# Small-head attentions: the weighting of a step lags by two steps and stands ahead of the third score tile

### What is the reference?

```python
x = x + _L0_attn_ref(_layernorm(x), ...)                     # state-space block
qh, kh, vh = heads of layernorm(x) @ wq.T + bq, ctx @ wk.T + bk, ctx @ wv.T + bv
logits = jnp.einsum('bhqd,bhkd->bhqk', qh, kh) * DEPTH ** -0.5
weights = jax.nn.softmax(logits, axis=-1)
out = jnp.einsum('bhqk,bhkd->bhqd', weights, vh)
x = x + (out.transpose(0, 2, 1, 3).reshape(b, -1, 256) @ wo.T + bo)   # ca
x = x + _L0_ffn_ref(...)
x = x + _L1_attn_ref(...)                                    # aa: same form, own keys
x = x + _L1_xattn_ref(...)
x = x + _L1_ffn_ref(...)
```

### What was edited?

The weighting of a step is done two steps later instead of one, `pr` has three slots of four tiles instead of two, and in every step the weighting moves from behind score tile 3 to a place between score tiles 1 and 2, behind the early max pair, the projection and the turns. In steps 0 and 2 of `ca` the second max pair moves from behind the weighting to behind score tile 2. On ScalarE the copy of a unit's output stays in step 1 of the next unit, but moves from ahead of its exponentials to behind the second.

```diff
@@ -1629,6 +1629,7 @@
 
 
     AHEAD, FIRST = 6, 3
+    LAG, SLOTS = 2, 3
     OUT, TURN, BACK = 0, 2, 3
     PAIRS = {8: (2, 2, 2, 2, 2, 2, 2, 2), 4: (1, 3, 1, 3)}[KT]
     CATCH_UP = {8: (1, 1, 1, 0, 0, 0, 0, 0), 4: (1, 0, 2, 0)}[KT]
@@ -1655,8 +1656,6 @@
         pairs = [j for j in range(first, first + PAIRS[kt]) if j < MP * UNITS]
         if PAIRS[kt] == 1:
             return [], pairs, []
-        if PAIRS[kt] == 2 and kt in (OUT, TURN):
-            return pairs[0:1], [], pairs[1:2]
         return pairs[0:1], pairs[1:2], pairs[2:]
 
     s_turns, m_turns = Turns(S_BANKS), Turns(2)
@@ -1683,7 +1682,7 @@
     with ExitStack() as ctx:
         pool_ = Pools(nc, ctx, tag)
         w_o, qs, ks, vs = loads.w_o, loads.qs, loads.ks, loads.vs
-        pr = pool_.sb("pr", [P, 4, 2, T])
+        pr = pool_.sb("pr", [P, SLOTS, 2, 2, T])
         mx = pool_.sb("mx", [P, 2, NT, GH, HALVES])
         neg = pool_.sb("neg", [P, NT, 32])
         turned_neg = pool_.sb("turned_neg", [P, 32, NT])
@@ -1775,14 +1774,16 @@
                     out = score_bank("tile", GH * (unit * KT + kt) + h)
                     pe.matmul(out, ks[rows, u, r, kt * P:(kt + 1) * P], qs[rows, u, r, :], start=True, stop=True).then_inc(s_ready, 1)
 
-                def weigh(unit, u, kt):
-
+                def weigh(step):
+
+                    unit, kt = step // KT, step % KT
+                    u = unit % GROUPS
                     if kt == 0:
                         pe.wait_ge(ot_done, unit)
                         pe.wait_ge(values_loaded[u], VALUE_LOADS * (unit // GROUPS + 1))
-                    pe.wait_ge(p_done, GH * (unit * KT + kt + 1))
+                    pe.wait_ge(p_done, GH * (step + 1))
                     for h in range(GH):
-                        last = pe.matmul(o_ps[32 * h:32 * h + 32, :], vs[:, u, kt, h, :], pr[:, 2 * (kt % 2) + h // 2, h % 2, :],
+                        last = pe.matmul(o_ps[32 * h:32 * h + 32, :], vs[:, u, kt, h, :], pr[:, step % SLOTS, h // 2, h % 2, :],
                                          start=(kt == 0), stop=(kt == KT - 1))
                     last.then_inc(pv_done, 1)
 
@@ -1835,17 +1836,17 @@
                                 turn_back(n)
                             else:
                                 project(n)
+                        step = unit * KT + kt
+                        if step >= LAG:
+                            weigh(step - LAG)
                         scores(unit, u, kt, 2)
                         for j in late:
                             max_pair(j)
                         scores(unit, u, kt, 3)
-                        if kt > 0:
-                            weigh(unit, u, kt - 1)
-                        elif unit > 0:
-                            weigh(unit - 1, (u - 1) % GROUPS, KT - 1)
                         for j in behind:
                             max_pair(j)
-                weigh(UNITS - 1, GROUPS - 1, KT - 1)
+                for step in range(UNITS * KT - LAG, UNITS * KT):
+                    weigh(step)
                 turn(UNITS - 1)
                 turn_back(UNITS // 2 - 1)
                 for n in range(UNITS - GROUPS - 1, UNITS):
@@ -1868,20 +1869,20 @@
                 def weight(unit, kt, h):
                     n = GH * (unit * KT + kt) + h
                     act.wait_ge(s_ready, n + 1)
-                    act.activation(pr[:, 2 * (kt % 2) + h // 2, h % 2, :], s_ps[:, s_turns.bank("tile", n), :], ACT.Exp,
+                    act.activation(pr[:, (unit * KT + kt) % SLOTS, h // 2, h % 2, :], s_ps[:, s_turns.bank("tile", n), :], ACT.Exp,
                                    scale=scale).then_inc(p_done, 1)
 
                 act.wait_ge(neg_turned, 1)
                 shift_row(act, 0, 1)
                 for unit in range(UNITS):
                     for kt in range(KT):
-                        if kt == 1 and unit > 0:
-                            keep_output(unit - 1)
-                        if unit * KT + kt > 1:
-
-                            act.wait_ge(pv_done, unit * KT + kt - 1)
+                        if unit * KT + kt >= SLOTS:
+
+                            act.wait_ge(pv_done, unit * KT + kt - SLOTS + 1)
                         weight(unit, kt, 0)
                         weight(unit, kt, 1)
+                        if kt == LAG - 1 and unit > 0:
+                            keep_output(unit - 1)
                         for kind, n in after(unit, kt):
                             if kind == "back":
                                 keep_back(n)
```

### Where does the old version spend its time?

How to read it: one execution, slowest core, us unless ns; L and a number is a source line. 1 busy time by engine, 2 the same in 40 slices (tenths; PEclk the granted TensorE clock), 3 DMA queues, 4 the chain that set the end, 5 groups by cost and what they waited for, 6 DMA issues and landing times. The chain is left out here.

```text
span 5187.8 us, 71148 instructions
## 1 busy us (share of the span) xinstructions
PE 4826.5 (93%) x23995; PEld 2643.1 (51%) x24010; DVE 3645.6 (70%) x6559; ACT 2944.7 (57%) x6256; POOL 2639.4 (51%) x1567
## 2 busy tenths in 40 slices
PE   6899997899999898899879999999999999999976
PEld 5555555344444487344445555555555555555533
DVE  8666666788888587788656666666676666666658
ACT  5677773477777654567534444444544444454457
POOL 5555554200000251530147878777787878777740
PEclk9999998799999999799989999999999999999989
DMA  6566667432222005432454333333334333343300
GB/s 219 194 232 239 232 231 237 133 88 71 74 74 69 12 1 184 124 92 82 155 142 98 80 95 88 88 90 85 96 80 98 86 90 90 86 97 78 90 17 29
DMA packets 344186, 576.28 MB, mean 111 GB/s; under 512 B 49120, under 2 KB 142368, under 8 KB 342800
## 3 DMA queue, kind: packets, MB, share of 16 engines
q1 hardware_dynamic: 341616, 567.53, 38.1%
q10 hardware_dynamic: 2208, 4.20, 0.2%
HBM read 335.54 MB, written 201.85 MB: 104 GB/s over the span
## 5 line engine op out<-in xcount | busy, mean ns | idle before, releaser
L3005 POOL TENSOR_TENSOR la_acc<-la_acc,la_pr 128x1024 f32<-128x1024 f32 x704 | 1696.6, 2410 | 491.9 <-ACT la_pr L2964 456.5
L2964 ACT ACTIVATE la_pr<-la_s_ps 128x512 f32<-128x512 f32 x1536 | 794.1, 603 | 972.4 <-PE la_s_ps L2813 970.3
L2820 PE MATMUL la_o_ps<-la_pr,lw_vf 128*64 128x512 f32 x3072 | 743.9, 605 | 0.0
L2812 PE MATMUL la_s_ps<-la_q_hl,lw_k_hh 128*128 128x512 f32 x1536 | 691.8, 450 | 1.8 <-ACT la_q_hs L2940 1.4
L1909 DVE TENSOR_REDUCE ca_mx<-ca_m_ps 128x2 f32<-128x1024 f32 x512 | 600.7, 1217 | 118.5 <-PE ca_m_ps L1769 118.5
L1871 ACT ACTIVATE ca_pr<-ca_s_ps 128x512 f32<-128x512 f32 x1024 | 542.0, 600 | 205.4 <-PE ca_s_ps L1776 202.1
L3026 DVE TENSOR_REDUCE la_mx<-la_m_ps 128x2 f32<-128x1024 f32 x384 | 462.9, 1205 | 212.0 <-PE la_m_ps L2795 203.8
L2813 PE MATMUL la_s_ps<-la_q_hs,lw_k_l 65*128 65x512 f32 x1536 | 608.3, 396 | 0.0
L3026 DVE TENSOR_REDUCE la_mx<-la_misc 128x2 f32<-128x1024 f32 x384 | 465.8, 1213 | 1.3 <-PE la_misc L2795 1.3
L2812 PEld LDWEIGHTS la_s_ps<-la_q_hl,lw_k_hh 128*128 128x128 f32 x1536 | 290.0, 189 | 243.2 <-ACT la_pr L2964 103.8
L2820 PEld LDWEIGHTS la_o_ps<-la_pr,lw_vf 128*64 128x64 f32 x3072 | 186.3, 136 | 346.4 <-issue 227.8
(11 more groups left out here) (414 smaller groups left out, 8980.3 us busy)
## 6 DMA issues: line engine op xcount, KB each, us to landing
lw_k_hh<-scratch_k_high SPq DMA_DIRECT2D x128, 512.0 KB, 6.5
scratch_k_high<-sc_k_high SPq DMA_DIRECT2D x128, 256.0 KB, 2.6
scratch_k_low<-sc_k_low SPq DMA_DIRECT2D x128, 256.0 KB, 2.8
lw_w_parts<-scratch_w_parts SPq DMA_DIRECT2D x64, 512.0 KB, 6.1
lw_k_l<-scratch_k_low SPq DMA_DIRECT2D x64, 512.0 KB, 8.4
lw_vf<-scratch_xv SPq DMA_DIRECT2D x64, 512.0 KB, 4.1
cl_ks<-scratch_k_rows SPq DMA_DIRECT2D x384, 64.0 KB, 2.8
scratch_vaug<-sc_v SPq DMA_DIRECT2D x16, 1024.0 KB, 4.4
```

The costliest lines, as they stand in the source:

```text
L2812: pe.matmul(s_ps[:, bank, :], k_hh[:, par, h, keys], q_hl[:, par, h, :], start=True, stop=False)
L2820: last = pe.matmul(o_ps[XD * h:XD * h + XD, :], vf[:, par, st, XD * h:XD * h + XD], pr[:, st % LAG, h, :], start=(st == 0), stop=(st == XT ...
L2964: act.activation(pr[:, st % LAG, h, :], s_ps[:, (2 * st + h) % 3, :], ACT.Exp, scale=scale).then_inc(p_done, 1)
L3005: pool.tensor_tensor(total, total, exps, ALU.add).then_inc(acc_done, 1)
```

### How long did it take before?

| | us |
|---|---|
| time, median | 5189.7 |
| span of the profiled execution | 5187.8 |
| PE / VectorE / ScalarE / GpSimd busy | 4826.5 / 3645.6 / 2944.7 / 2639.4 |
| `ca`: first and last exponential start at | 988.3, 1756.2 |
| `aa`: first and last exponential start at | 2105.3, 2531.8 |
| stretch 1180 to 1360 of `ca` (180 long): PE / VectorE / ScalarE busy | 172.44 / 150.78 / 132.97 |
| stretch 1540 to 1750 of `ca` (210 long): PE / VectorE / ScalarE busy | 197.99 / 158.99 / 155.71 |

### What was predicted before the run?

The prediction took a loop through one score bank, not a full engine, to bound plain cross-attention steps. With 32 us lost in the cross-attention and 12 us gained in the self-attention, it forecast 5209 us, range 5165 to 5245.

### Did it help?

Run time went up by 0.84%.

The changed kernel takes 5236.7 us (median of 4 runs, 5227.6 to 5247.8), 47 us more than before: ratio 1.0084, interval 1.0064 to 1.0103. It is slower by over 0.3%, inside the forecast range and above the forecast of 5209 us.

A forecast was written before the change was run, and what follows sets the result against it.

The forecast's parts named there:

- The change turns the loop through a score bank and does not open it, and the longer lag removes no wait: Plain cross-attention steps: still four score tiles per weighting and three banks; exponentials of the step before were already finished.
- The early pair costs 0.24 us in a plain step, 2.9 in all: Plain cross-attention steps: the early max pair, before in idle time, now stands behind the waiting tile; 2.66 becomes about 2.9 us.
- The forecast's other way: Early max pair hides beside tile 1: plain steps stay 2.67, special steps save about 0.9 a unit in both stages; near 5140 us.
- VectorE's waits in steps 0 to 3 go, and only 0.85 for a projection and 0.55 for a turn remain: Special steps: VectorE, fed behind tile 2, causes no waits; projection and turn stay on the loop, plus some 0.35 us.
- The cross-attention loses 32 us: Cross-attention: a unit goes from 24.0 to 24.95 us, given as 1.0 x 32 = 32 us lost.
- The self-attention gains 12 us: Self-attention: a unit goes from 13.3 to 12.9 us, two steps at 2.9, two at 2.66 with projection and turn, plus 0.35.

### Why the prediction had the direction right and the size low

The main cause of the 47 us: with three score banks and four score tiles from one weighting to the next, one tile in every step waits for an exponential, and what TensorE does or waits for between that tile and the next weighting adds to the step. Before, that was nothing (the waiting tile was the last, 0.42 us ahead of the weighting); the change put the early max pair, the projection and the turns there. Plain steps of the cross-attention went from 2.67 to 2.85 us, and its steps with a projection or a turn grew by 1.0 each; its steps 1 and 3, which gained up to 0.89, did not make up for it. With the early max pair alone moved out of the gap again, in the cross-attention only, plain steps took 2.61, the stage went from 799 to 758 us (768 before the change), and the kernel from 1.0084 to 1.0025 of the time before. With VectorE's work on the maxima halved, in the self-attention only, the kernel took 1.0036 of the time before. (The same stage with the same order differs by 5 to 6 us between runs.)

- **The change turns the loop through a score bank and does not open it, and the longer lag removes no wait: right for plain steps.** With the lag of two and the third slot alone the kernel took 1.0015 (1.0003 to 1.0026) of the time before; with the new place and the old lag it took 1.0118, with the same 2.85 us a plain step.
- **The early pair costs 0.24 us in a plain step, 2.9 in all: right in kind, a little high.** The gap from the waiting tile to the weighting grew from 0.42 to 0.67 us, but the loop now starts with a tile that goes alone, whose exponential starts 0.54 after it and not 0.59, and the step is 2.85. The forecast's other way, in which the pair hides beside tile 1 and plain steps stay at 2.67, is excluded by the 0.67 and by the 2.61 without the pair. (That way ends at 5132 us by its own 0.9 us in 64 units, not at 5140.) The pair's 0.24 was close to the 0.25 measured, though the forecast does not show how it comes from two starts 0.34 apart. The Trainium skill, in TensorE: Matmul & The Clock Gate, Part 3, The mechanism, says that a weight load overlaps matmuls in flight only when its row group differs; the changed kernel's trace agrees for the pair's first load, which begins at 1424.65 beside tile 1, loaded at 1424.64 on other rows. Both loads of the pair end by 1425.06, ahead of tile 1's modelled end at 1425.15, although the second uses tile 1's own rows, so the trace does not bear out the "only".
- **VectorE's waits in steps 0 to 3 go, and only 0.85 for a projection and 0.55 for a turn remain: this is the step that failed.** Steps 1 and 3 of the cross-attention did fall, from 3.73 to 2.84 us. But in the changed kernel the projection lengthened its step by 4.18 - 2.85 = 1.33 us and the turn by 3.70 - 2.85 = 0.85: from tile 1 to the projection's load it is 0.94 us and from there to the weighting 1.06, where without one tile 1 and the weighting are 0.67 apart, so 0.27 is waiting for a max bank (0.23 by the matmul's own row) and 1.06, not 0.85, the projection itself; of the turn 0.59 is its own, the rest waiting for a bank and the copy of the output. The kernel before has the same 1.06 from its projection's load to the next load, so the 0.85 was too low from the start. The waits are for VectorE: with the early pair taken out of the gap, steps 0 and 2 of the cross-attention stayed at 4.18 and 3.71 us, as the projection's wait for VectorE grew from 0.23 to 0.47 and the turn waited 0.38.
- **The cross-attention loses 32 us: measured 31.3, by luck, as errors offset each other.** Plain steps were taken too long (2.9 against 2.85) and steps 0 and 2 too short (3.75 and 3.45 against 4.18 and 3.70), every unit was given a projection, which 27 of the 32 have, and the forecast's own terms, 24.95 less 24.0, come to 30 us and not 32.
- **The self-attention gains 12 us: wrong, it lost 9.4.** (Without rounding, the forecast's terms give 15.) The forecast put its steps 0 and 2 at 2.66 plus projection or turn, 3.51 and 3.21; they take 4.18 and 3.70, as projection and turn wait 0.48 and 0.38 us for VectorE. With VectorE's maxima there taken over half the keys, and TensorE's and ScalarE's work unchanged, these steps took 3.66 and 3.29, the stage 415.5 us in place of 435.9, and the kernel 1.0036 of the time before. These 20 us, within the 5 or 6 us between runs, are nearly all of the 21 by which the stage missed its forecast, and most of the 28 by which the forecast loss of 19 us was too small.

What stays open: what the lag alone does to the two stages (780.1 against 767.8 us in the cross-attention, 420.9 against 426.5 in the self-attention), the small gain of the lag of two at the new place, and what moving the pair from behind the weighting gives by itself. A fourth score bank, which might take the wait itself away, was not tried.

### What carries over to other kernels?

When an engine works in order and one instruction in each round waits for a buffer, find that instruction first, and price each position by whether it lies ahead of it (in its idle time, free) or between it and the instruction that closes the round (on the loop, in full, unless a wait for another engine already covers it). A move that changes which instruction waits changes which neighbours are free: here 0.25 us of max pair passed from free to paid in the plain steps, and the waits of projection and turn on VectorE became part of the loop; in steps 0 and 2 those waits covered the pair, and taking it out shortened neither. The same gap repeated in every round was the sign of this loop. The Trainium skill, Perfetto Trace Analysis, section Identifying Performance Opportunities, says that a bubble that repeats can mean too few buffers for the next tile, and the trace agrees as far as it goes, with 0.65 us at tile 1 in every plain step and three score banks; no run had a fourth.

### What did the runs show of the hardware that was not expected?

Waits of a microsecond and less, added to a stage that had run at TensorE's full clock, went with a fall of that clock. In the run that put the first max pair behind tile 2 and the others behind tile 3 in both stages (5351.7 us), the self-attention had two max banks for three pairs in quick succession, and TensorE waited 0.96 us for VectorE twice in a unit and once more before each turn (0.97) and projection (0.37); the granted clock of that stretch fell from 1.00 to 0.82 (windows of the changed kernel, then of that one: stretch, its length, busy us of PE, PEld, DVE, ACT and POOL, granted clock, DMA share, GB/s).

```profile
2150.00:2500.00 350.00, 316.63 (x1876) 145.93 (x1875) 278.33 (x332) 230.73 (x448) 105.52 (x74) 1.00 0.31 89
```

```profile
2150.00:2500.00 350.00, 286.42 (x1374) 120.78 (x1372) 203.69 (x244) 172.18 (x326) 75.08 (x54) 0.82 0.22 62
```

A weighting took 1.94 us in the stretch 2412.3 to 2417.8, whose granted clock is 0.69, and 1.06 in the next, 2417.8 to 2423.0, at 1.00, so the clock moves between its two levels (1.2 and 2.4 GHz) from one step to the next. The stage went from 435.9 to 585.6 us. The waits alone account for about half of these 150 us: they grew by some 2.4 us a unit (0.96 twice, 0.97 and 0.37, less the 0.48 and 0.38 of the changed kernel), 77 us in 32 units by estimate. How much of the rest is the clock was not separated.
